# One transfer for all small inputs, a rewritten head, and additions and products moved between the engines of a two-layer kernel

**Profiler page.** How to read it: one execution, slowest core, us unless ns; L and a number is a source line. 1 busy time by engine, 2 the same in 40 slices (tenths; PEclk the granted TensorE clock), 3 DMA queues, 4 the chain that set the end, 5 groups by cost and what they waited for, 6 DMA issues and landing times.

```text
span 833.7 us, 10652 instructions
## 1 busy us (share of the span) xinstructions
PE 650.3 (78%) x2836; PEld 263.2 (32%) x2836; DVE 686.8 (82%) x1104; ACT 538.7 (65%) x1050; POOL 598.5 (72%) x561
## 2 busy tenths in 40 slices
PE   0406756868988879988988779979888798889798
PEld 0102111322433334423333334324333243234353
DVE  1588997988999997999999987999999978994252
ACT  2726673677879854588789844777799724565541
POOL 1278786778989894689989873888899855764341
PEclk9756867879999999999999999999999999999899
DMA  9460525052505260334323430626041601400001
GB/s 310 127 176 1 130 76 152 8 123 76 152 1 129 77 151 14 67 126 116 88 61 95 124 79 13 157 74 152 13 105 64 152 13 38 115 1 1 1 1 51
DMA packets 42781, 71.09 MB, mean 85 GB/s; under 512 B 5729, under 2 KB 12385, under 8 KB 42721
## 3 DMA queue, kind: packets, MB, share of 16 engines
q1 hardware_dynamic: 38832, 63.07, 29.6%
q10 hardware_dynamic: 3888, 7.34, 2.4%
HBM read 32.12 MB, written 4.72 MB: 44 GB/s over the span
## 4 chain that ended last, share of the span: by engine, by line
PE 28%; DVE 22%; POOL 18%; issue 17%; ACT 11%; DMA 2%; SPq 1%; DVEq 0%; POOLq 0%; ACTq 0%
DVE xr L862 11%; POOL b_ring L721 9%; PE pa L1082 8%; PE pz L1157 4%; DVE prod L876 3%; PE px L1248 2%; ACT xr L453 2%; POOL hid L726 2%; PE y L1148 2%; DVE th L882 2%; PE px L1244 2%; PE px L1185 2%; POOL hid_raw L732 1%; POOL dt_sb L705 1%; DVE stats L798 1%
## 5 line engine op out<-in xcount | busy, mean ns | idle before, releaser
L721 POOL TENSOR_TENSOR b_ring<-dtb,bc 128x512 f32<-128x512 f32 x256 | 323.9, 1278 | 52.7 <-DVE xr L862 34.1
L453 ACT ACTIVATE xr<-dtb,a_neg 128x512 f32<-128x512 f32 x256 | 176.5, 690 | 63.8 <-DVE prod L876 53.6
L876 DVE TENSOR_TENSOR prod<-xr,bc 128x512 f32<-128x512 f32 x256 | 172.1, 672 | 0.0
L862 DVE TENSOR_TENSOR_SCAN xr<-xr,carry,b_ring 128x512 f32<-128x512 f32 x128 | 163.8, 1280 | 2.4 <-ACT xr L453 1.1
L862 DVE TENSOR_TENSOR_SCAN xr<-xr,b_ring 128x512 f32<-128x512 f32 x128 | 155.9, 1219 | 6.7 <-ACT xr L453 5.7
L1082 PE MATMUL pa<-wide,q_w 128*128 128x512 f16 (+1 forms) x384 | 95.7, 380 | 21.4 <-DVE th L882 11.9
L1148 PE MATMUL y<-prod,reduce_w 128*32 128x512 f32 x512 | 78.1, 686 | 19.0 <-DVE prod L876 19.0
L726 POOL TENSOR_TENSOR hid<-th,hid 128x512 f16<-128x512 f32 x64 | 74.2, 1160 | 13.9 <-ACT hid L468 13.9
L732 POOL TENSOR_TENSOR hid_raw<-th,hid_raw 128x512 f16<-128x512 f32 (+1 forms) x48 | 55.6, 1158 | 39.5 <-ACT hid_raw L478 39.5
L1082 PE MATMUL pa<-xh,q_up 128*128 128x512 f16 x128 | 51.8, 405 | 28.9 <-POOL wkv_sb L763 17.3
L460 ACT ACTIVATE th<-pa,scale_sb 128x512 f32<-128x512 f32 x64 | 43.2, 674 | 45.5 <-PE pa L1082 45.3
(11 more groups left out here) (153 smaller groups left out, 1121.2 us busy)
## 6 DMA issues: line engine op xcount, KB each, us to landing
bc<-bc_scratch SPq DMA_DIRECT2D x64, 256.0 KB, 3.1
dtb<-dt_sb SPq DMA_DIRECT2D x64, 256.0 KB, 4.3
dtb<-dtu SPq DMA_DIRECT2D x64, 256.0 KB, 4.9
xtok<-in_x_tok SPq DMA_DIRECT2D x8, 512.0 KB, 5.9
xc<-in_x_cm SPq DMA_DIRECT2D x8, 512.0 KB, 6.5
out_cm<-xc ACTq DMA_DIRECT2D x16, 256.0 KB, 2.0
wide<-in_w SPq DMA_DIRECT2D x2, 704.0 KB, 9.7
hid_raw<-in_w_up ACTq DMA_DIRECT2D x1, 1024.0 KB, 6.4
```

The costliest lines, as they stand in the source:

```text
L453: nc.scalar.activation(xr[:, n % RING, :], dtb[:, 0, slot, :], ACT.Exp, scale=a_neg[:, k:k + 1]).then_inc(a_done, 1)
L721: nc.gpsimd.tensor_tensor(out=b_ring[:, n % BRING, :], in0=dtb[:, 1, slot, :], in1=bc[:, 0, nb, :], op=ALU.mult).then_inc(b_done, 1)
L862: nc.vector.tensor_tensor_scan(out=bank, data0=bank, data1=b_ring[:, n % BRING, :], initial=carry[:, v:v + 1] if j else 0.0, op0=ALU.mult, ...
L876: nc.vector.tensor_tensor(out=prod[:, n % PROD, :], in0=xr[:, n % RING, :], in1=bc[:, 1, nb, :], op=ALU.mult).then_inc(prod_done, 1)
```

**Timings so far.**

| what | value |
| --- | --- |
| median of three runs | 830.41 us (829.99 to 834.04) |
| the profiled execution | 835.54 us, span 833.7 us |
| PE busy in the span | 650.3 us (78%) |
| VectorE (DVE) busy | 686.8 us (82%) |
| ScalarE (ACT) busy | 538.7 us (65%) |
| POOL busy | 598.5 us (72%) |
| PE in its last 59 us | 51.08 us busy |
| mean granted TensorE clock | 0.925 of full speed |

**Reference program.**

```python
# x is (4, 1024, 256)
xn = layernorm(x)
B, C = xn @ W_B.T, xn @ W_C.T                          # 16 states
dt = softplus((xn @ W_dt_in.T) @ W_dt_out.T + b_dt)
s  = exp(A * dt) * s + dt * B * xn                      # scan over time
y  = sum_n(C * s) + D * xn
wu, wg, wd = (ternary(w, mean(abs(w))) for w in (W_up, W_gate, W_down))
x = x + y + (silu(xn @ wu.T) * (xn @ wg.T)) @ wd.T
xn = layernorm(x)
Q, K, V = elu(xn @ wq.T + bq) + 1, elu(xn @ wk.T + bk) + 1, xn @ wv.T + bv
att = Q @ (K.T @ V) / (Q @ sum(K) + 1e-8)               # each head
x = x + att @ wo.T + bo + (sigmoid(xn @ q(w1).T) * (xn @ q(w2).T)) @ q(w3).T
```

**Patch.** All small inputs lie in one array and come in one transfer, ahead of the weights on the same queue; the attention weights are loaded later. The head takes the magnitudes of each layer-0 weight in two halves between the steps of the first block, uses free PSUM banks, and quantises the three layer-1 weights and scales the attention weights inside the loop. In the loop, PE adds x into y and into the output, and the bias of K into its projection; ScalarE copies y and the output out of PSUM; for 4 of 16 tiles of layer 0's gate, ScalarE copies the gate out of PSUM and POOL multiplies. The tables of all four engines hold new slots. The diff, cut to its core:

```diff
+POOL_GATES = tuple(s for s in range(S0) if s % 4 == 1)
+DVE_GATES = tuple(s for s in range(S0) if s not in POOL_GATES)
...
-A_TANH0, A_HIGH0 = 0, 3
...
+A_TANH0 = (0, 6, 7, 11, 13, 20, 24, 28, 31, 36, 41, 44, 46, 50, 56, 60)
+A_GATE0 = (6, 20, 40, 52)
+A_HIGH0 = (2, 8, 11, 15, 18, 26, 29, 30, 39, 42, 43, 47, 54, 57, 59, 62)
...
+A_Y = (19, 35, 51, 63)
...
+A_OUT = (101, 106, 111, 118)
...
+G_GATE0 = (8, 24, 42, 55)
+G_LOW0 = (5, 9, 13, 19, 21, 26, 29, 30, 40, 43, 44, 49, 55, 58, 62, 62)
+G_LOW1 = (60, 64, 68, 71, 78, 84, 89, 92, 96, 102, 106, 107)
...
+G_ATTN = (5, 11, 46)
...
-V_ADD_Y = (20, 36, 52, 68)
...
-V_K = (53, 55, 57, 60, 79, 82, 84, 86)
...
-V_OUT = (101, 104, 109, 112)
...
+V_GATE0 = (2, 7, 9, 13, 16, 22, 26, 29, 33, 39, 44, 46, 49, 54, 59, 62)
+V_TIMES0 = (3, 9, 13, 16, 26, 30, 33, 44, 47, 49, 59, 63)
+V_GATE1 = (58, 61, 64, 69, 74, 76, 82, 89, 93, 96, 100, 106)
+V_DOWN = (34, 37, 66, 68)
+V_WEIGHTS = (0, 0, 1, 3, 6, 6, 9, 14, 16)
...
+P_U0 = (0, 5, 6, 10, 13, 18, 23, 27, 32, 36, 40, 42, 47, 50, 55, 60)
+P_G0 = (2, 5, 7, 13, 14, 20, 24, 29, 33, 40, 42, 44, 48, 51, 59, 62)
+P_U1 = (54, 59, 62, 66, 73, 73, 80, 86, 89, 95, 99, 103)
+P_G1 = (56, 59, 64, 67, 73, 73, 80, 87, 90, 95, 99, 105)
...
+P_SUM1 = 0
...
@@ inputs @@
...
+        small = sb("small", [P, SMALL_W])
...
-            for dst, src in ((ident[:, :], ident_in), (reduce_w[:, :], reduce_in), (heads[:, :], heads_in),
-                             (head_of[:, :], head_of_in), (a_neg[:, :], a_log),
-                             (win_sb[:, :, :], w_in.rearrange("(k p) m -> p k m", p=P)), (wdt_sb[:, :], w_dt_out),
-                             (cols[:, 0, :], b_dt.rearrange("(k p) -> p k", p=P)),
-                             (cols[:, 1, :], d_skip.rearrange("(k p) -> p k", p=P)),
-                             (cols[:, 2, :], bq.rearrange("(k p) -> p k", p=P)),
-                             (cols[:, 3, :], bo.rearrange("(k p) -> p k", p=P))):
-                with nc.allow_non_contiguous_dma(reason="a few short columns"):
-                    sp.dma_start(dst, src).then_inc(w_small, 16)
+            sp.dma_start(small[:, :], small_in).then_inc(w_small, 16)
+            for n, w in enumerate((w_up, w_gate, w_down)):
+                sp.dma_start(raw0[:, n, :].rearrange("p (k m) -> p k m", k=w.shape[0] // P),
+                             w.rearrange("(k p) m -> p k m", p=P)).then_inc(w_raw0[n], 16)
...
+                    if b == 0 and j == 0:
+                        attention_weights()
...
@@ scalar @@
...
+            def magnitudes0(n, part):
+                act.wait_ge(w_raw0[n], 16)
+                k = 2 * n + part
+                cut = slice(part * F0, (part + 1) * F0)
+                nc.scalar.activation(junk[:, cut], raw0[:, n, cut], ACT.Abs, accum_out=mag[:, k:k + 1])\
+                    .then_inc(abs_done, 1)
+                act.wait_ge(abs_done, k + 1)
+            def magnitudes1(n):
+                m = (KC * F1, KC * F1, RAW1)[n]
+                nc.scalar.activation(junk[:, 0:m], raw1[:, n, 0:m], ACT.Abs, accum_out=mag[:, 6 + n:7 + n])\
+                    .then_inc(abs_done, 1)
+                act.wait_ge(abs_done, 7 + n)
...
+            def copy_gate0(b, s):
+                act.wait_ge(g0_ps, S0 * b + s + 1)
+                hid0_free(b, s)
+                nc.scalar.activation(gate_copy[:, slot0(s), :], pa[:, 1, :], ACT.Copy).then_inc(gc0_done, 1)
...
+            def evict_y(b, k):
+                act.wait_ge(red_done, GROUPS * b + 4 * k + 4)
+                nc.scalar.activation(half(b, k // KC)[:, k % KC, :], y[:, :], ACT.Copy).then_inc(y_free, 1)
...
+                bank = x_bank("kv", m, t)
+                act.wait_ge(kv_ps, 8 * m + t + 1)
+                if m == 0:
+                    act.wait_ge(quant, 6)
+                if m or t >= 2:
+                    act.wait_ge(kf_done, 8 * m + t - 1)
+                nc.scalar.activation(k_all[:, 1, t % 2, :], bank[:, 0:H], ACT.Relu, scale=-1.0).then_inc(km_done, 1)
+                nc.scalar.activation(k_all[:, 0, t % 2, :], bank[:, 0:H], ACT.Relu)
...
+            def evict_out(m, n):
+                j, c = n // KC, n % KC
+                act.wait_ge(y2_ps, 4 * m + n + 1)
+                nc.scalar.activation(half(m, j)[:, c, :], x_bank("out", m, n)[:, :], ACT.Identity,
+                                     bias=cols[:, 3, c:c + 1]).then_inc(out_done, 1)
...
-            normalise0(0, 0, 0)
-            normalise0(0, 0, 1)
-            parts0(0, 0, 0)
-            parts0(0, 0, 1)
-            magnitudes(0)
-            low(0, 0)
-            softplus_parts(0, 0, 0)
-            softplus_parts(0, 0, 1)
+            magnitudes0(0, 0)
+            magnitudes0(0, 1)
+            act.wait_ge(xnt_ps0, 1)
+            nc.scalar.activation(xs0[:, 0, 0, :], pz[:, :], ACT.Copy, scale=X_SCALE).then_inc(first_xs, 1)
+            nc.scalar.activation(xh0[:, 0, 0, :], pz[:, :], ACT.Copy, scale=X_SCALE).then_inc(xh_done0, 1)
+            act.wait_ge(first_xs, 2)
+            nc.scalar.activation(xh0[:, 0, 1, :], px[:, :], ACT.Copy, scale=X_SCALE).then_inc(xh_done0, 1)
+            act.wait_ge(low_ps, 1)
+            nc.scalar.activation(lbc[:, :], xr[0:RANK + 2 * NS, 0, :], ACT.Copy).then_inc(low_sb, 1)
+            magnitudes0(1, 0)
+            magnitudes0(1, 1)
+            for c in range(KC):
+                act.wait_ge(pre_ps, c + 1)
+                nc.scalar.activation(dt_sb[:, c, :], xr[:, 1 + c, :], ACT.Abs, bias=cols[:, 0, c:c + 1]).then_inc(sp_abs, 1)
             softplus_exp(0, 0)
             softplus_ln(0, 0)
-            magnitudes(1)
-            act.wait_ge(setup_dve, 2)
+            magnitudes0(2, 0)
+            magnitudes0(2, 1)
+            act.wait_ge(w_raw1, 4 * 16)
+            act.wait_ge(raw_tail, 1)
+            for n in range(3):
+                magnitudes1(n)
+            act.wait_ge(setup_dve, 1)
+            act.wait_ge(pre_free, 2)
...
@@ gpsimd @@
...
+            def times_gate0(b, s):
+                slot = th0[:, s % 2, :]
+                pool.wait_ge(t1_done, S0 * b + s + 1)
+                pool.wait_ge(gc0_done, pool_gate(b, s) + 1)
+                nc.gpsimd.tensor_tensor(out=slot, in0=slot, in1=gate_copy[:, slot0(s), :], op=ALU.mult)\
+                    .then_inc(m0_done, 1)
...
+            def attention_weights(b, i):
+                if b:
+                    return
+                if i == 0:
+                    pool.wait_ge(w_attn, 4 * 16)
+                    nc.gpsimd.tensor_scalar(wq_sb[:, :, :], wq_sb[:, :, :], X_UNDO, None, ALU.mult).then_inc(setup_pool, 1)
+                elif i == 1:
+                    nc.gpsimd.tensor_scalar(wkv_sb[:, :, :], wkv_sb[:, :, :], X_UNDO, None, ALU.mult).then_inc(setup_pool, 1)
+                else:
+                    for c in range(KC):
+                        last = nc.gpsimd.tensor_tensor(out=v_bias[:, c, :], in0=v_bias[:, c, :], in1=heads, op=ALU.mult)
+                    last.then_inc(setup_pool, 1)
...
-            pool.wait_ge(w_attn, 4 * 16)
-            nc.gpsimd.tensor_scalar(wq_sb[:, :, :], wq_sb[:, :, :], X_UNDO, None, ALU.mult).then_inc(setup_pool, 1)
-            nc.gpsimd.tensor_scalar(wkv_sb[:, :, :], wkv_sb[:, :, :], X_UNDO, None, ALU.mult).then_inc(setup_pool, 1)
-            for c in range(KC):
-                last = nc.gpsimd.tensor_tensor(out=v_bias[:, c, :], in0=v_bias[:, c, :], in1=heads[:, :], op=ALU.mult)
-            last.then_inc(setup_pool, 1)
...
@@ vector @@
...
+            def quantise0(n):
+                w, q = ((q_up, UP_Q), (q_gate, UP_Q), (q_down, 1.0))[n]
+                thresholds(slice(n, n + 1), n + 1, F0 * H, y[:, n:n + 1])
+                below(n, raw0[:, n, :], KC * F0, q)
+                above(n, raw0[:, n, :], KC * F0, q)
+                ternary(n, flat(w), KC * F0)
+            def quantise1(b, i):
+                if b:
+                    return
+                if i == 0:
+                    thresholds(slice(3, 6), 4, F1 * H, px[:, 0:3])
+                n, size = 3 + i // 3, (KC * F1, KC * F1, RAW1)[i // 3]
+                src, q = raw1[:, i // 3, 0:size], (UP_Q, W2_Q, W3_Q)[i // 3]
+                if i % 3 == 0:
+                    below(n, src, size, q)
+                elif i % 3 == 1:
+                    above(n, src, size, q)
+                else:
+                    ternary(n, flat((q_w1, q_w2, q_w3)[i // 3]), size)
...
-            def add_y(b, k):
-                j, c = k // 2, k % 2
-                dve.wait_ge(red_done, GROUPS * b + 4 * k + 4)
-                if c == 0:
-                    dve.wait_ge(xc_in[(NJ * b + j) % 3], 16 * ((NJ * b + j) // 3 + 1))
-                x = half(b, j)[:, c, :]
-                nc.vector.tensor_tensor(out=x, in0=y[:, :], in1=x, op=ALU.add).then_inc(y_free, 1)
...
-            def k_bias(m, t):
-                dve.wait_ge(kv_ps, 8 * m + t + 1)
-                if m or t >= 2:
-                    dve.wait_ge(kf_done, 8 * m + t - 1)
```

(135 more changed lines are left out.)

288 lines of the change are left out of this document (148 added, 140 removed).

**Effect.** New time over old: 0.9459, so faster.

The changed kernel takes 787.32 us (786.68 to 787.91) against 832.22 us for the kernel before on the same chip; the ratio is 0.9459, with a 95% interval of 0.9422 to 0.9496. The profiled execution spans 786.1 us, 47.6 us less than the 833.7 us of before.

What follows compares the result with a forecast made beforehand. The prediction took VectorE, busy 93.37 of 100 us, as the loop's busiest engine, with PE at 88 holding back part of the gain, and PE as the tail's bound: 830 - 18 - 25 + 2 = 789 us, range 770 to 810.

Steps and rivals of the forecast that it cites:

- The step of the loop: Loop: VectorE sheds 36 us net of quantising; with PE already at 88 of 100 us, 25 us are counted on.
- The step of PE's own price: PE in the loop: 64 matmuls for x cost about 10 us; with those for bias and output, near 28 us.
- The step of the bias: PE in the loop: K's bias costs 32 short matmuls, while VectorE loses 13 us of bias additions.
- The step of the head: Before the scan: the first scan moves from 58.33 us to near 40 us, 18 us saved.
- The step of the tail: Tail, bound by PE: four more matmuls and a longer way for the last output, 2 us lost.
- The rival: Loop: PE becomes the limit and the new order delays the scan, 27 us lost, near 839 us; chance of slower 0.04.

**Why the forecast time was right, and where its steps were not.**

The kernel became 5.4% faster, 787.32 us against 832.22 us, where 789 us was forecast. The main cause is that VectorE was relieved of additions and products in the loop, together with an order of steps on all engines (the slot tables) that fits the new division of work. With the three additions (x to y, the bias to K, x and bias to the output) put back on VectorE and PE's matmuls for them left out, the changed kernel took 813.7 us, and with the gate products put back as well 826.49 us. The new head alone (one transfer, magnitudes in halves, layer-1 weights quantised in the loop), with the old division and the old slot tables, took 818.0 us. By the starts of the scans, the loop from unit 32 (the first of the 256 units whose scan takes over a state) to unit 255, the last, went from 622.5 to 574.8 us; it took 610.6 us with the additions back, and 621.2 us with the gate products back as well.

**The step of the loop** said that VectorE sheds 36 us net of the quantising that moves into the loop, that PE at 88 of 100 us would hold part of it back, and that 25 us remain. That work taken from VectorE shortens the loop was right; the size, and what was said to hold it back, were not. From the first scan to the last the loop got 35.5 us shorter (695.2 to 659.7 us). VectorE's busy time there fell by only 18.7 us (22.5 us with the tail) where 36 were said; the layer-1 quantising alone took 15.4 us of the loop and not 11. Its idle time fell by 16.7 us, a gain that the forecast did not have. Behind unit 32, where nothing is quantised any more, the gain was 47.7 us, with 34.3 us less work on VectorE and 13.3 us less idle time. A part of the idle time had stood in front of the moved additions: before, VectorE waited 16.1 us in front of K's bias and 12.7 us in front of the output's addition for PE, beside the 12.0 and 9.6 us that these groups were busy. PE became the busiest engine, 98.43 us of one stretch of 100 us, and 47% of the chain that ended last goes through it, against 28% before. Whether it holds the loop back now, and by how much, was not tried and stays open.

**The step of PE's own price** said 10 us for x into y and 28 us in all. It divided the busy time of the sums over the states by records, but each f32 matmul leaves two: the 64 matmuls of x into y left 128. In the trace x into y takes 18.8 us, the bias of K 20.1 + 2.8 us and x into the output 12.9 + 4.4 us, 59 us together. PE's busy time in the span rose by less, since records of one group overlap those of another: by 28.5 us from the kernel before (650.3 to 678.8 us), and by 35.8 us from the changed kernel with the three additions back on VectorE (643.0 us).

**The step of the bias** took a matmul of one row and 256 columns for "short". In the trace its mean record is 426 ns. Another of one row against 258 columns has 428 ns, and that of the identity against 258 columns with all 128 rows 381 ns, so few rows saved nothing. The Trainium skill, "TensorE: Matmul & The Clock Gate", "Why this matters for your kernels", says that a single matmul with K=32 takes the same time as one with K=128. The trace agrees in kind, with one row in place of 32.

**The step of the head** said 18 us, from a first scan near 40 us. The first scan came at 35.9 us, 22.4 us earlier, but by unit 32 only 10.2 us were left. The new head alone, with the loop as before, was 14.7 us ahead at unit 32 and 13.2 us at the end (818.0 against 831.16 us). The layer-1 weights were not saved but moved: with them quantised ahead of the first scan again, that scan comes 12 us later, and the kernel takes 788.4 us, the same as 787.32 us within the noise. The forecast allowed for this with 11 us taken back in the loop. What it did not have is that quantising got longer: its 18 instructions took 7.66 + 7.75 + 8.31 = 23.7 us before and 9.93 + 10.64 + 10.05 = 30.6 us after. That this costs the kernel its 6.9 us is read from the traces and was not tried. The last 4.5 us between 14.7 and 10.2 us belong to the new division and order.

**The step of the tail** said 2 us lost, for four matmuls. The tail lost 10.3 us, from 80.2 to 90.5 us, and with the additions back on VectorE it was 80.4 us. PE's work behind unit 255, in the groups of the changed kernel that the kernel before did not have (x into the output, K's bias in two banks, and x into y):

```profile
L1380 PE MATMUL xr<-xc,small 128*128 128x512 f32 x8 | 4.4, 628 | 1.2 <-issue 1.2
...
L1321 PE MATMUL xr<-bkv_sb,one 1*128 1x256 f32 x6 | 2.8, 548 | 0.0
...
L1272 PE MATMUL y<-xc,small 128*32 128x512 f32 x8 | 1.1, 604 | 0.0
...
L1321 PE MATMUL px<-bkv_sb,one 1*128 1x256 f32 x2 | 0.7, 426 | 0.0
```

These are 9.0 us on the engine that is busy 79.00 of the last 89.20 us. In the tail VectorE is busy 21.03 us: there the move takes work from an idle engine and gives it to the one that ends last. The forecast counted four matmuls, those of the output, which are 4.4 us of it. It left out the bias of the four K tiles that fall behind unit 255 (3.5 us) and the last quarter of x into y (1.1 us).

**The rival** was that PE becomes the limit and the new order puts its matmuls and the longer gate chain ahead of what the scan waits for, so that the kernel ends near 839 us. PE did become the busiest engine, but the loss did not come about with the new slot tables. (Its loop of 667 us stands in no trace: from the first scan to the last it was 695.2 us.) The rival's kind of loss is real: with the new division of work in the slot tables of the kernel before, the kernel took 930.48 us, and VectorE was idle for 176.3 us of the loop instead of 42.9 us. So neither the division nor the order is worth anything alone. The new slots with the old division kept the loop behind unit 32 at 621.2 us, and the new division with the old slots made it 717.7 us. In that old order some 40 us of the time were the gate products on POOL (889.76 us with them on VectorE) and some 72 us the additions on PE and ScalarE (818.0 us with these back on VectorE too). Which single step of the old order holds them up was not tried and stays open; the slots of the new steps in it were chosen for the experiment.

In the forecast's own parts the head gave 22.4 us where 18 were said, the loop from the first scan to the last 35.5 us where 25 were said, and the tail took 10.3 us where 2 were said: -22.4 - 35.5 + 10.3 = -47.6 us for the profiled executions, against -41 us forecast. The sum came near partly by luck, since the tail was off the other way than the head and the loop, and since in the loop less work left VectorE than was said while an unforeseen fall of its idle time more than made up for it.

**What to carry to other kernels.**

Where one engine sets the pace, work taken from it comes back only if the order of steps on all engines fits the new division: here the same division took 787.32 us in one order and 930.48 us in another. Test the two together and apart before either is given the credit. Count with a step not only its own time but also the wait in front of it. Price a stage by where a fixed piece of work stands in both traces (here the scan of unit 32), not by when the first piece starts, as work moved behind that point is still there. And look at the last batch by itself: a move that pays in the loop can load the engine that ends the kernel.

**What the runs showed of the hardware.**

The same VectorE comparison over 128x2048 elements took 1.28 us in the kernel before and at 22.91 us of the changed one, and 2.28 us at 28.77 us:

```profile
30.70 1.28 DVE L843 TENSOR_SCALAR hid<-hid_raw,scale_sb 128x2048 f16<-128x2048 f32 x1
```

The slow ones of the changed kernel lie where POOL works on the time steps (start, length):

```profile
26.59 2.15 POOL L787 TENSOR_TENSOR dtu<-dt_sb,xs 128x512 f32<-128x512 f32 x1
28.69 1.27 POOL L784 TENSOR_TENSOR dt_sb<-dt_sb,dtu 128x512 f32<-128x512 f32 x1
30.04 2.13 POOL L787 TENSOR_TENSOR dtu<-dt_sb,xs 128x512 f32<-128x512 f32 x1
```

POOL's instruction of 28.69 us keeps its 1.27 us and ends at 29.96 us. VectorE's of 28.77 us lasts until 31.05 us, 1.09 us behind that end. POOL's next, at 30.04 us, lasts 2.13 us, until 1.12 us behind the end of VectorE's. So of two that overlap, the one that started first kept its length, and the other took about what was left of the first and then its own: 1.19 + 1.28 = 2.47 us against 2.28 us measured, and 1.01 + 1.26 = 2.27 us against 2.13 us (1.26 us is the length of this POOL product at 45.37 us of the kernel before, where nothing holds it up). The Trainium skill, "SBUF — State Buffer", section "SBUF: two separate sides", says that the shared pair of ports goes to whichever of a VectorE instruction of certain kinds and a POOL instruction starts first, for the whole instruction, and that the other fully blocks. The trace agrees but for these 0.14 to 0.19 us. No run here took POOL's work away, so how much of the 6.9 us by which the 18 quantising instructions as a whole got longer comes from it is not shown.

Eleven small loads came in later than one larger one. The last of the eleven, 1.0 KB, was issued at 8.12 us and needed 8.2 us to land, and so came in at about 16 us. The single one of 393.0 KB was issued at 1.23 us, ahead of the weights on its queue, needed 4.0 us, and came in at about 5 us (issues: start, length; then KB, us to landing):

```profile
8.12 0.73 SPq L332 DMA_DIRECT2D cols<-in_bo  x1
cols<-in_bo SPq DMA_DIRECT2D x1, 1.0 KB, 8.2
```

```profile
1.23 0.49 SPq L350 DMA_DIRECT2D small<-in_small  x1
small<-in_small SPq DMA_DIRECT2D x1, 393.0 KB, 4.0
```

The two kernels differ in more than the number of these loads: in the one before, ScalarE's queue was loading the layer-0 weights at the same time. No run took the two apart.
